# One block for three parts, the end of attention re-ordered, and second-product weights made piece by piece

**Profiler page.** How to read it: one execution, slowest core, us unless ns; L and a number is a source line. 1 busy time by engine, 2 the same in 40 slices (tenths; PEclk the granted TensorE clock), 3 DMA queues, 4 the chain that set the end, 5 groups by cost and what they waited for, 6 DMA issues and landing times.

```text
span 2493.6 us, 61283 instructions
## 1 busy us (share of the span) xinstructions
PE 2366.6 (95%) x21010; PEld 2223.3 (89%) x21010; DVE 1788.9 (72%) x2919; ACT 1330.7 (53%) x3663; POOL 1815.8 (73%) x1787
## 2 busy tenths in 40 slices
PE   4999999999999999976999999999989999999998
PEld 3888888888888888866999999999989999999998
DVE  4788777777878778766767676767567777777776
ACT  2666666666666666664555555555543343433332
POOL 3777777777777777776777777777897767666775
PEclk8999999999999999998999999999999999999999
DMA  7434444344443444323343434343365665556563
GB/s 239 129 124 125 133 138 133 118 128 134 137 135 120 130 136 143 104 76 104 136 156 143 160 143 151 145 156 144 143 224 173 191 188 184 180 185 189 173 191 127
DMA packets 288978, 372.26 MB, mean 149 GB/s; under 512 B 28544, under 2 KB 202752, under 8 KB 288768
## 3 DMA queue, kind: packets, MB, share of 16 engines
q1 hardware_dynamic: 288768, 369.57, 45.5%
HBM read 251.81 MB, written 117.70 MB: 148 GB/s over the span
## 4 chain that ended last, share of the span: by engine, by line
PE 49%; POOL 3%; DVE 1%; issue 1%; ACT 0%; DMA 0%; SPq 0%; DVEq 0%; POOLq 0%; ACTq 0%
PE up L1490 14%; PE up L1488 14%; PE up L1489 14%; PE turn L1488 2%; PE turn L1489 2%; PE turn L1490 2%; PE turn L244 1%; POOL raw L162 1%; POOL gu L1184 0%; POOL s1p L1191 0%; POOL gu L1183 0%; DVE wc L328 0%; POOL gu L1193 0%; DMA gu<-gated 0%; DVE st L209 0%
## 5 line engine op out<-in xcount | busy, mean ns | idle before, releaser
L1488 PE MATMUL up<-T,wc 128*128 128x256 f32 x1792 | 512.3, 286 | 31.8 <-DVE gu L1368 10.0
L1490 PE MATMUL up<-T,wc 128*128 128x256 f32 x1792 | 509.6, 284 | 0.0
L1489 PE MATMUL up<-T,wc 128*128 128x256 f32 x1792 | 506.8, 283 | 0.0
L657 POOL TENSOR_TENSOR s<-s,rinv 128x512 f32<-128x512 f32 x256 | 268.6, 1050 | 258.3 <-DVE rinv L789 258.0
L714 ACT ACTIVATE s<-s,nmx 128x128 f32<-128x128 f32 x1024 | 398.2, 395 | 29.3 <-DVE nmx L783 24.2
L1488 PEld LDWEIGHTS up<-T,wc 128*128 128x128 f32 x1792 | 340.9, 190 | 35.3 <-ACT p1c L1268 11.3
L1488 PE MATMUL up<-wc,gs 128*128 128x256 f32 x1280 | 360.3, 281 | 0.0
L1489 PE MATMUL up<-wc,gs 128*128 128x256 f32 x1280 | 360.2, 281 | 0.0
L1490 PE MATMUL up<-wc,gs 128*128 128x256 f32 x1280 | 360.2, 281 | 0.0
L650 POOL TENSOR_TENSOR bias<-bias,mneg 128x512 f32<-128x512 f32 x256 | 335.6, 1334 | 11.0 <-DVE mneg L794 11.0
L1489 PEld LDWEIGHTS up<-T,wc 128*128 128x128 f32 x1792 | 342.3, 191 | 0.0
(11 more groups left out here) (211 smaller groups left out, 6924.1 us busy)
## 6 DMA issues: line engine op xcount, KB each, us to landing
bias<-in_bias SPq DMA_DIRECT2D x128, 512.0 KB, 5.4
gated<-gu SPq DMA_DIRECT2D x128, 512.0 KB, 2.6
adab<-ada_rows SPq DMA_DIRECT2D x64, 512.0 KB, 5.3
gbuf<-gated SPq DMA_DIRECT2D x64, 512.0 KB, 3.8
gu<-gated SPq DMA_DIRECT2D x63, 512.0 KB, 3.9
xin<-in_x SPq DMA_DIRECT2D x32, 512.0 KB, 4.9
resid<-rout SPq DMA_DIRECT2D x64, 256.0 KB, 2.0
r<-resid SPq DMA_DIRECT2D x16, 1024.0 KB, 5.9
```

The costliest lines, as they stand in the source:

```text
L657: pool.tensor_tensor(s[:, b, heads, :], s[:, b, heads, :], rinv[:, b, heads].unsqueeze(2).to_broadcast([P, HG, S]), ALU.mult).then_inc(pro ...
L1488: pe.matmul(out_ap, sh, mh, start=start, stop=False)
L1489: pe.matmul(out_ap, sh, ml, start=False, stop=False)
L1490: return pe.matmul(out_ap, sl, mh, start=False, stop=stop)
```

**Starting point.**

| | us |
|---|---|
| median of 3 runs | 2489.56 (2488.66 to 2496.43) |
| profiled execution, its own time | 2495.35 |
| its span | 2493.6 |
| PE busy | 2366.6 (95%) |
| POOL busy | 1815.8 (73%) |
| DVE busy | 1788.9 (72%) |
| ACT busy | 1330.7 (53%) |

**Reference program.**

```python
emb = jax.nn.silu(_sin_emb(timestep)) @ W_ada + b_ada
scale, shift = jnp.split(emb[:, None, :], 2, axis=-1)
x = _ln(src) * (1.0 + scale) + shift
q, k, v = ...                       # x @ Wq + bq and so on, 16 heads of 32
scores = jnp.einsum('bhqd,bhkd->bhqk', q / math.sqrt(HEAD_DIM), k) + attention_bias
scores = jnp.where(src_mask, -jnp.inf, scores)
ctx = jnp.einsum('bhqk,bhkd->bhqd', jax.nn.softmax(scores, axis=-1), v)
x = x + (ctx @ Wo + bo)             # ctx with its heads side by side
h = _ln(x) * g2 + beta2
return x + _gelu2(h @ W1 + b1) @ W2 + b2   # W1 512x2048, W2 2048x512
```

**Modification.**

1. The three blocks become parts of one block: the waits of all engines for each other, and SyncE's wait for the last residual store at the end of attention, go. What later parts need of earlier ones is now waited for by semaphores (`w_low`, `stored`).
2. In the last steps of attention, two of the v projections are put off into the last two steps, VectorE takes two of the normalizations of probabilities from GpSimd, the first group's turned copies and high halves move by a step, and the statistics of the second group are taken at the end of attention.
3. SyncE loads W1's unit 7 one step sooner. The units of W2 are made in single pieces, unit 4 after the last group of "up" rather than in it, and the combinations of the first gated columns one step later.

```diff
-        block = ctx.enter_context(nc.Block())
...
+    with ExitStack() as hold, nc.Block() as block, ExitStack() as whole:
...
             run(sp, step)
-            for b in range(2):
-                sp.wait_ge(r_out[b], DMA * PAIRS)
...
-                if on.prev:
-                    normalize_p(t - 1, 1 - b, G - 1)
-                if on.end == -1:
-                    weights.sums(pool, 1)
-                if on.end == 0:
-                    weights.sums(pool, 2)
+                if on.prev and not on.last:
+                    normalize_p(pool, t - 1, 1 - b, G - 1)
+                if on.end in (-2, -1):
+                    second.sums(pool, 0, on.end + 2)
...
-                if on.end in (-3, -2):
-                    second.sums(pool, 0, on.end + 3)
+                if on.end == 0:
+                    for m in (1, 2):
+                        weights.sums(pool, m)
...
                 elif on.last:
                     invert(t - 1, 1 - b, G - 1)
+                    normalize_p(dve, t - 1, 1 - b, G - 1, prob_dve)
                     add_residual(t - 2, p - 1, (u - 1) % UNROLL, b)
+                    for m in range(second.NB):
+                        second.statistics(dve, 1, m)
...
+                if on.end == -1:
+                    at_least(pe, v_ready, t)
+                    project_v(t, norm.xT[u % 2], b)
...
+                if on.end == -2:
+                    at_least(pe, q_copied, PAIRS * G)
+                    at_least(pe, v_ready, t)
+                    project_v(t, norm.xT[u % 2], b)
...
+            pieces = {1: ((0, 0),), 2: ((0, 1), (1, 0)), 3: ((1, 1),), 4: ((2, 0),), 5: ((2, 1), (3, 0)), 6: ((3, 1),)}
+            return [(J + m, piece) for m, piece in pieces.get(j, ())]
...
+            pieces = {0: ((4, 0), (4, 1)), 1: ((5, 0), (5, 1)), 2: ((6, 0),), 3: ((6, 1),), 4: ((7, 0),), 5: ((7, 1),)}
+            return [(J + m, piece) for m, piece in pieces.get(j, ())]
...
-                if first and j in (1, 4):
+                if first and j in (1, 3):
                     weights.load(sp, 6 if j == 1 else 7)
...
             def before_down():
                 c22_u4(K - 1, 3)
+                weights.sums(pool, J + 4)
+                sums(2, 2)
                 gather(K - 2, 2)
                 gather(K - 1, 3)
-                sums(2, 2)
```

More of the change, by code:

```diff
@@ L91, in __init__ @@
         self.xt_done, self.x_hi, self.x_split = sem("xt_done"), sem("x_hi"), sem("x_split")
+        self.w_low = {n: sem(f"w{n}_low") for n in "vkq"}
     def load(self, sp, q, u):
@@ L278, with __init__ @@
     AT = (3, 4, 5, 6, 7, 1, 0, 2)
-    def __init__(self, nc, ctx, d, raw, wc, units):
-        sem = lambda name: ctx.enter_context(nc.semaphore(name))
+    def __init__(self, nc, hold, d, raw, wc, units):
+        sem = lambda name: hold.enter_context(nc.semaphore(name))
         self.units, self.wc, self.raw = units, wc, raw
@@ L329, in low, with setup_part @@
                           ALU.subtract).then_inc(self.w_ready, 1)
-def setup_block(nc, d, w, norm, ada_rows, bq_s, bk_c, bv_bc, raw_o, wo_in, bo_bc):
+def setup_part(nc, block, hold, d, w, norm, ada_rows, bq_s, bk_c, bv_bc, raw_o, wo_in, bo_bc):
     B, DM = d["x"].shape[0], d["x"].shape[2]
@@ L513, in _ @@
             low(dve, 2, range(CH // 2))
-Half = namedtuple("Half", "attn prev done mask bias proj turn gains stats load norm tail last split_o first_o end")
+Half = namedtuple("Half", "attn prev done mask bias proj value turn gains stats load norm tail last split_o first_o begin end")
 def half(p, b, pairs):
@@ L673, in step @@
                 if on.attn:
-                    normalize_p(t, b, 0)
+                    normalize_p(pool, t, b, 0)
                 if on.mask:
                     add_mask(p + b, 1 - b, G - 1)
-                if on.attn:
-                    normalize_p(t, b, 1)
+                if on.attn and on.end != -1:
+                    normalize_p(pool, t, b, 1)
                 if on.stats:
@@ L722, in step @@
                     exps(t - 1, 1 - b, G - 1)
+                if on.end in (-2, -1):
+                    act.wait_ge(q_done, PAIRS * G)
+                    second.high(act, 0, 0, 0, on.end + 2)
                 if on.proj:
@@ L727, in step @@
                     copy_pT(t - 1, 1)
-                if on.end in (-3, -2):
-                    second.copy(act, 0, on.end + 3, 1)
+                if on.end == -3:
+                    second.copy(act, 0, 0, 1)
                 if on.attn:
@@ L738, in step @@
                     copy(*kq, 2)
+                if on.end == -3:
+                    second.copy(act, 0, 1, 0)
                 if on.attn:
@@ L751, in step @@
                     act.wait_ge(second.cols_in, 3 * DMA)
[L752 to L757, removed]
+                    second.copy(act, 0, 0, 0)
+                if on.end == -3:
+                    second.copy(act, 0, 1, 1)
                 if on.end == 0:
+                    act.wait_ge(v_done, B)
                     for piece in range(2):
@@ L810, in step @@
                 if on.tail:
-                    invert(t - 1, 1 - b, G - 1)
                     if on.mask:
                         negate_mask(p + b, 1 - b)
-                    for g in range(G):
+                    scores(t, p, b, 0)
+                    highest(t, b, 0)
+                    scores(t, p, b, 1)
+                    invert(t - 1, 1 - b, G - 1)
+                    for g in range(2, G):
                         scores(t, p, b, g)
-                        if g < 2:
-                            highest(t, b, g)
-                    for g in range(2, G):
+                    for g in range(1, G):
                         highest(t, b, g)
                     add_residual(t - 2, p - 1, (u - 1) % UNROLL, b)
+                    if b:
+                        dve.wait_ge(v_done, B)
+                    second.low(dve, 0, 0, 0, b)
                 elif on.last:
                     invert(t - 1, 1 - b, G - 1)
+                    normalize_p(dve, t - 1, 1 - b, G - 1, prob_dve)
                     add_residual(t - 2, p - 1, (u - 1) % UNROLL, b)
+                    for m in range(second.NB):
+                        second.statistics(dve, 1, m)
                 else:
@@ L851, in step @@
                     norm.spread(dve, p + 3)
-                if on.end == -1:
-                    second.low(dve, 0, 0, 0, 0)
                 if on.prev:
@@ L908, in transpose_p @@
             def transpose_p(t, b, g, more):
-                at_least(pe, prob_ready, t * G + (g + 1))
+                if more or g == 0:
+                    at_least(pe, prob_ready, t * G + (g + 1))
+                else:
+                    pe.wait_ge(*{1: (prob_dve, 1), 2: (prob_ready, t * G + 2), 3: (prob_dve, 2)}[g])
                 if more:
@@ L954, in step @@
                 wm, done = (wq, q_done) if b else (wk, k_done)
+                if on.begin is not None and on.proj:
+                    pe.wait_ge(norm.w_low["q" if b else "k"], 2 if b else 1)
                 if on.proj:
-                    at_least(pe, v_ready, t + 2)
+                    at_least(pe, v_ready, t + 2 if on.value is not None else B - 2)
+                    if on.value is None and b:
+                        at_least(pe, k_copied, q * G + 3)
                     project_t(q, x, 0, wm, done)
+                if on.end == -1:
+                    at_least(pe, v_ready, t)
+                    project_v(t, norm.xT[u % 2], b)
                 if on.prev:
@@ L971, in step @@
                     transpose_p(t - 1, 1 - b, 3, on.attn)
+                if on.end == -3:
+                    second.transpose(pe, 0, 1, 0)
                 if on.proj:
@@ L985, in step @@
                     pe.wait_ge(norm.x_split, B)
-                if on.end in (-4, -3):
-                    second.transpose(pe, 0, on.end + 4, 0)
+                    second.transpose(pe, 0, 0, 0)
+                if on.end == -3:
+                    second.transpose(pe, 0, 1, 1)
                 if on.mask:
                     qk(t + 1, u + b, 1 - b)
+                if on.end == -2:
+                    at_least(pe, q_copied, PAIRS * G)
+                    at_least(pe, v_ready, t)
+                    project_v(t, norm.xT[u % 2], b)
                 if on.prev:
@@ L997, in step, with feed_part @@
                     project_o(t - 1)
-                if on.end in (-4, -3):
-                    second.transpose(pe, 0, on.end + 4, 1)
+                if on.end == -4:
+                    second.transpose(pe, 0, 0, 1)
             run(pe, step)
-def feed_block(nc, d, norm, weights, places, resid, gated, psX, out):
+def feed_part(nc, block, hold, d, norm, weights, places, resid, gated, psX, out):
     B, S, DM = d["x"].shape
@@ L1073, in copies_at @@
         def copies_at(first):
-            return ((3, 3), (6, 6)) if first else ((0, 1), (4, 4))
+            return ((3, 4), (6, 6)) if first else ((0, 1), (4, 4))
         def sums_at(first):
@@ L1130, in up @@
```

(149 more changed lines are left out.)

73 lines of the change are left out of this document (39 added, 34 removed).

**Effect.** About level: a run takes 0.48% less time than it did.

The changed kernel takes 2481.85 us (median of 8) against 2492.13 us (median of 8): ratio 0.9952, 95% interval 0.9937 to 0.9968, so 0.48% faster, some 12 us (8 to 16). The prediction was 2467 us, with a range that ended at 2481. Two of the eight launches of the changed kernel were slow, at 2597.40 and 5896.74 us; the ratio leaves them out, and the median of the other six is 2480.67 us.

The account below looks back on a forecast made before the run. TensorE was taken to bound the kernel over nearly the whole span, with gains only where it idles. The terms 6.5 + 3 + 5 + 5 + 2.5 + 1 = 23 us led from 2489.6 to 2466.5; predicted 2467 us, range 2450 to 2481.

Parts of the forecast that it names:

- First hand-over: From attention to "up", where TensorE stands idle: savings of 6.5 us, 3 us and 5 us were forecast, besides the clock.
- the block's end: Between attention and "up": TensorE's 8.9 us wait goes, "up" starts 1 to 3 us after attention's last matmul; 6.5 us saved.
- the end of attention: Attention's last two steps: v projections fill gaps and VectorE takes work that GpSimd did there late; 3 us.
- the late raw unit: First group of "up": a 9.0 us TensorE wait, traced to a unit SyncE asked for late; 5 of 9 us saved.
- the clock: In three stretches with the clock at 0.74 to 0.86: shorter gaps keep it up; 2.5 us added to the gain.
- part of the gain comes back as waits: First group of "up": GpSimd is nearly as busy as the units are long, so waits return; no size given.
- Second hand-over: From "up" to "down": moving a unit's combinations behind the last group frees GpSimd for some 3 us; 5 us saved.
- The end of the setup: At the end of the setup: about 1 us saved.

**Why the prediction was half right.**

**The main cause.** The kernel became 0.48% faster because TensorE no longer waits at a block's end between attention and "up". With the blocks joined and no instruction moved, the stretch of the trace around this hand-over shrank by 8.8 us, from 728.8 to 720.1 (by 6.6 against a second profile that has the block's end), and the kernel took 0.9970 of the time before (0.9957 to 0.9984). The new end of attention and a raw weight unit asked for a step sooner took another 7.1 us from it. The hand-over from "up" to "down" gave 2.5 us back.

**First hand-over: right, and its terms nearly so.** The forecast was 6.5 us for the block's end, 3 for the end of attention and 5 for the late raw unit, with a share of 2.5 for the clock: 14.5 to 17. Measured were 15.8, or 13.6 against the second profile with the block's end. The block's end gave 6.6 to 8.8 us against 6.5: TensorE goes on 0.2 us after attention's last matmul, where 1 to 3 us were allowed, and "up" itself gets 1.1 to 1.5 us longer. The engine that held the block's end last was SyncE, which went on issuing loads of weight units for 4.5 us after VectorE's last instruction; in both profiles that have the block's end "up" began 0.7 us after the last of these issues. The last residual store, issued at 1122.9 us, takes 2.1 us to land by the median of two such stores, so it isn't what came last. The raw unit gave 3.3 us in "up" (in one block, end of attention unchanged) or 4.8 (all else changed) against 5. The end of attention and the work that goes with it gave some 2 us ahead of "up" and 0.9 to 2.4 in it, against 3. The forecast that part of the gain comes back as waits fits: the waits of 8.9 and 9.0 us are gone, but the sum of TensorE's waits fell by 10.9, from 26.5 to 15.6. From 1140 to 1160 us GpSimd is busy 19.6 of 20 us and TensorE 15.4.

**Clock: right in kind and about in size.** In the stretch from 1120 to 1140 us the granted clock rose from 0.74 to 1.00, that is 2.4 GHz throughout; from 1140 to 1160 it fell from 1.00 to 0.83, after waits of 2.7, 1.1 and 1.4 us. A size can be estimated from the spacing of the 128x256 matmuls, which start 0.12 us apart at the higher level and 0.21 at the lower, 1.2 GHz. In the first 90 us of "up" 68 start at the wide spacing before and 45 after, and in the 160 us from the last transpositions of "up" 54 and 44, which is an estimate of 2 and 1 us against 2.5. It is not apart from the stretches' numbers but inside them.

**Second hand-over: the step that failed.** The forecast took 5 us off here, by moving one unit's combinations behind the last group so that GpSimd is free for the first gated columns. TensorE does start "down" earlier, 75.5 us after the last transpositions of "up" against 81.7, and the wait of 5.8 us before it is gone. But nothing was removed from GpSimd, which from 1786 to 1880 us is busy 85.4 of 94 us before and 86.1 after, and the waits came up further on: 5.5 us for columns in three waits and 4.9 us for the last weight unit, where 5.8 and 2.7 stood. All waits of TensorE there sum to 15.4 us, 13.5 before. The stretch grew by 2.5 us. With this order alone in the kernel before, the time was 1.0017 of it (1.0003 to 1.0030) and the stretch 1.6 us longer; with it put back in the changed kernel, the stretch was 1.3 us shorter. The four profiles with the old order have 166.4 to 167.8 us there and the three with the new one 168.0 to 169.1. So the gain of 5 us is excluded, and a loss of some 1.5 us is the order's; the last 1 us is within what same code differs by.

**What the failed step overlooked** is one crossing of orders. GpSimd makes the combinations of the last unit before those of the next columns, while ScalarE and VectorE take the columns first. In the kernel before, GpSimd too made the columns' first; the change moved the unit's combinations one step forward on GpSimd alone. ScalarE therefore stood 3.2 us over finished combinations (1860.3 to 1863.5 us). With these two exchanged on ScalarE and VectorE and GpSimd as it was, the stretch took 163.7 us, 4.3 to 5.4 less than in the profiles that have the crossing and 2.9 less than before, up to 0.9 of it due to a faster speed of "down" in that execution. So 2 to 3 of the 5 us forecast could be had here; the sum of GpSimd's work didn't forbid it.

**The end of the setup** was to give 1 us. No gain is seen: TensorE's transposition in attention's loop came at 1028.2 us before and at 1029.3 after, and in eight profiles between 1027.8 and 1029.8. Forecast against measured, the sum is then 17 (with the whole clock term) against 15.8, 5 against -2.5, and 1 against -1.0: 23 against 12.3 us. (23 off 2489.6 is 2466.6 and not 2466.5.)

**GpSimd beside VectorE.** Four combinations of 128x256 took GpSimd 2.96 us at 1791.8 us in the kernel before, where VectorE ran three additions of 0.42 us that each read one source in PSUM, and 6.22 us at 1854.0 us in the changed kernel, beside VectorE's subtractions of two SBUF operands. A pair of those (128x768) took 3.17 us there, and 2.18 us at 1921.5 us in the kernel before with GpSimd idle. The Trainium skill, SBUF — State Buffer, Terms, says that VectorE and GpSimd take turns at one port pair, each holding it for a whole instruction; the trace agrees in that both get longer side by side (6.22 against 2.96 us, 3.17 against 2.18). So busy time in a row can hold time in which the engine only stands beside the other.

**What to carry to other kernels.**

A wait for all engines between stages costs what the trace shows in front of the next stage's first instruction; here that was 7.4 to 8.9 us, and 6.6 to 8.8 came back when only data was waited for. Moving work on an engine that is busy 9 of 10 us moved the waits here and did not lessen their sum: before taking a gain from the wait that is seen, follow the same engine to the next one. And where one engine makes inputs for another that also works in order, compare both orders, piece by piece; a crossing showed as 3.2 us over finished data, and exchanging it brought 3.4 to 5.4 us, more than the re-ordered stretch had lost.

**What had not been expected of the hardware.**

The loop of "down" runs at one of two speeds, with the clock granted in full all through. Busy time from 1940 to 2440 us of the changed kernel, and of the one with one block alone:

```profile
1940.00:2440.00 500.00, 500.00 (x4216) 500.00 (x4215) 352.48 (x267) 192.51 (x227) 353.41 (x300) 1.00 0.59 184
```

```profile
1940.00:2440.00 500.00, 500.00 (x4264) 500.00 (x4263) 360.75 (x268) 194.41 (x229) 371.61 (x305) 1.00 0.59 185
```

4216 or 4264 matmuls in 500 us are 118.6 or 117.3 ns each. Six of the eight profiles have the slower speed and two the faster, and the rest of the kernel took 565.1 us in the six and 558.7 or 558.8 us in the two. The timed runs of the kernel before also fall in two bunches, near 2489 and near 2496 us. Both bunches stand in one kernel, so the change doesn't decide between the speeds; what does was not found. The Trainium skill, TensorE: Matmul & The Clock Gate, "Wait — 56ns, not 53.3ns?", puts matmuls back to back at their columns over 2.4 GHz and some 2.5 ns, which is an estimate of 109 ns for 256 columns; here neither speed reaches it.
